# Four slots for tanh and difference, and the second output half spread over the gate stage

**Trace summary.** One profiled execution on the slowest core, in us unless ns is written; L12 is line 12 of the kernel. 1 busy time (PEld: TensorE's weight loads), 2 busy tenths in 40 slices (PEclk: granted clock), 3 DMA queues, 4 the chain that ended last, 5 costly groups with the idle time before them and its releaser, 6 DMA issues.

```text
span 2427.0 us, 42353 instructions; the slowest of 8 cores (2411.2 to 2427.0 us)
## 1 busy us (share of the span) xinstructions
PE 2141.1 (88%) x13410; PEld 1147.3 (47%) x13410; DVE 1682.8 (69%) x2852; ACT 761.1 (31%) x1474; POOL 516.0 (21%) x608
## 2 busy tenths in 40 slices
PE   3788887988898864398999999999999999999997
PEld 2456655655666532144444444444444444444443
DVE  3678787887877774466886766776766767728764
ACT  1467665666666651121210210211201201201100
POOL 0133334665656662000001001000000000000001
PEclk9899999999999986699999999999999999999998
DMA  9866664456666542422333423423333432222322
GB/s 287 216 198 213 198 214 146 143 182 182 182 188 187 188 135 94 145 92 105 130 137 116 157 87 122 149 99 118 139 105 104 156 105 105 104 72 106 119 70 104
DMA packets 91686, 345.77 MB, mean 142 GB/s; under 512 B 10704, under 2 KB 23376, under 8 KB 77136
## 3 DMA queue, kind: packets, MB, share of 16 engines
q1 hardware_dynamic: 63504, 285.83, 35.4%
q10 hardware_dynamic: 23040, 46.15, 5.0%
q0 software_dynamic: 4928, 11.08, 3.0%
HBM read 291.18 MB, written 62.91 MB: 146 GB/s over the span
## 4 chain that ended last, share of the span: by engine, by line
PE 65%; DVE 9%; DMA 8%; issue 6%; DVEq 5%; ACT 4%; POOL 2%; SPq 1%; ACTq 1%; POOLq 0%
PE ps L748 30%; PE ps L797 18%; PE ps L624 5%; PE ps L451 4%; DMA slab<-tff 3%; PE ps L462 2%; DMA y1d<-res 2%; DVE d L988 1%; ACT P L1342 1%; DVEq L1262 1%; DMA res<-xin 1%; DVEq L990 1%; DVEq L866 1%; DVE mx L1201 1%; POOL d L1529 1%
## 5 line engine op out<-in xcount | busy, mean ns | idle before, releaser
L748 PE MATMUL ps<-xqT,ring 128*128 128x512 bf16 x4096 | 905.5, 383 | 22.2 <-DVE inner L1179 20.8
L748 PEld LDWEIGHTS ps<-xqT,ring 128*128 128x128 fp8e4 x4096 | 402.3, 99 | 511.5 <-issue 46.4
L1478 ACT ACTIVATE sg<-ps,mcols 128x512 f32<-128x512 f32 x256 | 175.9, 687 | 1084.9 <-PE ps L748 999.4
L797 PE MATMUL ps<-ring,q 128*128 128x512 fp8e4 x2048 | 445.4, 379 | 1.8 <-ACT xqT L1460 1.8
L1179 DVE TENSOR_TENSOR inner<-sg,ps 128x512 f32<-128x512 f32 x256 | 174.9, 683 | 207.4 <-PE ps L748 206.4
L797 PEld LDWEIGHTS ps<-ring,q 128*128 128x128 bf16 x2048 | 200.0, 98 | 241.7 <-issue 4.6
L1205 DVE TENSOR_REDUCE pm<-inner 128x512 f32<-128x2048 f32 x56 | 206.4, 3685 | 2.8 <-DVE inner L1179 2.4
L1342 ACT ACTIVATE P<-ps,nmax 128x128 bf16<-128x128 f32 x512 | 146.3, 375 | 142.1 <-DVE nmax L867 142.1
L1599 POOL TENSOR_TENSOR yrs<-ymv,cols 128x1 f32<-128x1 f32 x32 | 7.0, 219 | 857.2 <-DVE ymv L1105 857.2
L1154 DVE TENSOR_TENSOR qt<-inner,sxbc 128x512 f32<-128x512 f32 x256 | 174.9, 684 | 3.8
L451 PE MATMUL ps<-xhT,wk 128*128 128x256 bf16 x1024 | 131.1, 288 | 47.5 <-ACT th L1384 42.1
(11 more groups left out here) (143 smaller groups left out, 2515.7 us busy)
## 6 DMA issues: line engine op xcount, KB each, us to landing
slab<-tff SPq DMA_DIRECT2D x192, 512.0 KB, 5.3
ring<-tape SPq DMA_DIRECT2D x96, 1024.0 KB, 4.8
res<-xin SPq DMA_DIRECT2D x32, 512.0 KB, 5.7
y1d<-res SPq DMA_DIRECT2D x32, 512.0 KB, 6.3
ys<-y1d SPq DMA_DIRECT2D x32, 512.0 KB, 7.3
y1nd<-ys ACTq DMA_DIRECT2D x32, 512.0 KB, 2.7
yb<-y1nd SPq DMA_DIRECT2D x32, 512.0 KB, 7.2
yout<-yb ACTq DMA_DIRECT2D x32, 512.0 KB, 2.7
```

The lines of the kernel that those rows point to most:

```text
L748: mm = e.matmul(pf(bs + og % 4), seg[:, ((og % 8) * 8 + k) * 128:((og % 8) * 8 + k + 1) * 128], A("xqT")[:, (i % 2) * 4096 + k * 512:(i % ...
L797: mm = e.matmul(pf(bk + t), A("q2")[:, kk * 512 + t * 128:kk * 512 + (t + 1) * 128], seg[:, (kk % 16) * 512:(kk % 16 + 1) * 512], start=(k ...
L1478: e.activation(A("sg")[:, (c % 2) * 512:(c % 2 + 1) * 512], pf(bank_s(i) + (2 * c) % 4), AF.Silu, scale=A("mcols")[:, 0:1]).then_inc(sm["a ...
```

**Starting point.**

| what | value |
|---|---|
| median of 3 runs | 2430.12 us (2428.44 to 2701.0) |
| the profiled execution, its own time | 2428.52 us |
| its span, slowest core | 2427.0 us (cores 2411.2 to 2427.0) |
| TensorE busy | 2141.1 us (88%) |
| VectorE busy | 1682.8 us (69%) |
| ScalarE busy | 761.1 us (31%) |
| GpSimd busy | 516.0 us (21%) |
| TensorE busy in 120 us, from 460 to 580 us (attention) | 105.77 us, granted clock 0.97 |
| TensorE busy in 167 us, from 1587 to 1754 us (second layer) | 163.47 us, granted clock 0.99 |

**Computes.**

```python
# x: (16, 2048, 1024)
def attn(x):
    q, k, v = split(x @ qkv_w + qkv_b)              # 16 heads of 64
    local = window_attention(q, k, v)               # a row sees the 128 before it
    rq = x @ rq_w + rq_b                            # 4 heads of 64
    rk, rv = split(pooled32(x) @ rkv_w + rkv_b)     # 64 means of 32 rows
    remote = softmax(mask(rq @ rk.T / 8)) @ rv @ rout_w + rout_b
    gate = sigmoid(local @ gl_w + remote @ gr_w)    # per row and head
    return (gate * local + (1 - gate) * remote) @ out_w + out_b

def ffn(x):                                         # ternary weights, 8-bit rows
    h = silu(bit(x, w_gate)) * bit(x, w_up)         # 1024 -> 4096
    return bit(h, w_down)                           # 4096 -> 1024

x = layernorm(x + attn(x))
x = layernorm(x + ffn(x))
```

**Change tried.**

`d` and `th` get four slots in place of two, so each tanh and difference waits for the mix of its own number one unit earlier. GpSimd takes all four differences in step 4. In step 2, and in `FILL`, the fourth query projection stands ahead of the four remote ones. In the second layer the finished tile's second output half goes to pairs 0, 7, 14 and 21 of the gate stage, its norms to 2, 9, 16 and 23, and its stores to 4, 11, 18 and 25; the transposes that reuse those banks wait for one quarter each, and the reload of the residual is issued at m = 6 in place of m = 3.

```diff
--- before.py
+++ after.py
@@ -48,7 +48,7 @@
 
 FILL = [[("o", 2, -2), ("o", 3, -2), ("q", 0, 1), ("at", 0, -1)],
         [("q", 1, 1), ("q", 2, 1), ("lpv", 0, -1)],
-        [("r", 0, -1), ("r", 1, -1), ("q", 3, 1), ("r", 2, -1), ("r", 3, -1), ("rkv", 0, 0)],
+        [("q", 3, 1), ("r", 0, -1), ("r", 1, -1), ("r", 2, -1), ("r", 3, -1), ("rkv", 0, 0)],
         [("lt", 1, -1), ("ls", 0, 0), ("rq", 0, 1), ("k", 0, 1)],
         [("g", 0, -1), ("g", 1, -1), ("g", 2, -1), ("g", 3, -1), ("k", 1, 1), ("k", 2, 1)],
         [("k", 3, 1), ("x", 0, 2), ("x", 1, 2), ("v", 0, 1)],
@@ -229,7 +229,7 @@
         ("wgl", 128, BF16), ("wgr", 128, BF16), ("xb", 2048, BF16), ("xhT", 4096, BF16),
         ("qT", 4096, BF16), ("kT", 4096, BF16), ("vT", 4160, BF16), ("P", 1536, BF16),
         ("PT", 1024, BF16), ("PTm", 2048, BF16), ("localQ", 2048, BF16), ("localT", 2048, BF16), ("mixT", 2048, BF16),
-        ("hr", 2048, BF16), ("d", 1024, F32), ("th", 1024, BF16), ("latoT", 512, BF16),
+        ("hr", 2048, BF16), ("d", 2048, F32), ("th", 2048, BF16), ("latoT", 512, BF16),
         ("rqT", 512, BF16), ("lsm", 512, F32), ("lp", 512, BF16), ("lattnT", 512, BF16),
         ("poolT", 1024, BF16), ("pools", 64, F32), ("rkbd", 256, BF16), ("rvbd", 256, BF16), ("res", 2048, F32),
         ("newer", 128, U8), ("latmask", 1024, BF16), ("valid", 2, F32), ("bcols", 28, F32),
@@ -403,7 +403,7 @@
                 if m == 2 and i >= 2:
                     for t in range(QG):
                         s_y1(e, i + 2, t)
-                if m == 3 and i >= 1:
+                if m == 6 and i >= 1:
                     s_res(e, i - 1)
             if i < 2:
                 for t in range(QG):
@@ -665,14 +665,11 @@
                     if old:
                         t_lpv(e, v - 1)
                 if j == 2:
-                    if old:
-                        t_r(e, v - 1, 0)
-                        t_r(e, v - 1, 1)
                     if new:
                         t_qk(e, "q", v + 1, 3)
                     if old:
-                        t_r(e, v - 1, 2)
-                        t_r(e, v - 1, 3)
+                        for i in range(4):
+                            t_r(e, v - 1, i)
                     if now:
                         t_rkv(e, v)
                 if j == 3:
@@ -725,7 +722,7 @@
         e.wait_ge(sm["v_yq"], QG * i + t + 1)
         bk = bank_o(i - 1) + t
         if i >= 3:
-            e.wait_ge(sm["v_e1"], QG * (i - 3) + QG)
+            e.wait_ge(sm["v_e1"], QG * (i - 3) + t + 1)
         for k in range(8):
             mm = e.transpose(pb(bk, k * 128, (k + 1) * 128),
                              A("xqTM")[:, t * 1024 + k * 128:t * 1024 + (k + 1) * 128],
@@ -982,10 +979,10 @@
             ALU.mult, ALU.add).then_inc(sm["v_r"], 1)
 
     def v_mix(e, u, i):
-        d = A("d")[:, (i % 2) * 512:(i % 2 + 1) * 512]
+        d = A("d")[:, i * 512:(i + 1) * 512]
         e.wait_ge(sm["g_d"], 4 * u + i + 1)
         e.wait_ge(sm["a_th"], 4 * u + i + 1)
-        e.scalar_tensor_tensor(d, A("th")[:, (i % 2) * 512:(i % 2 + 1) * 512], 1.0, d, ALU.add,
+        e.scalar_tensor_tensor(d, A("th")[:, i * 512:(i + 1) * 512], 1.0, d, ALU.add,
                                ALU.mult)
         e.drain()
         e.scalar_tensor_tensor(A("mixT")[:, i * 512:(i + 1) * 512], A("hr")[:, i * 512:(i + 1) * 512],
@@ -1181,10 +1178,10 @@
                             pf(bank_s(i) + (2 * c + 1) % 4), ALU.mult).then_inc(sm["v_in"], 1)
             if i >= 1 and c + 1 < 32:
                 v_qround(e, i - 1, c + 1, None)
-            if i >= 2 and c < QG:
-                v_half1(e, i - 2, c, bank_s(i - 1))
-            if i >= 2 and 2 <= c < 2 + QG:
-                v_norm(e, i - 2, c - 2)
+            if i >= 2 and c % 7 == 0 and c // 7 < QG:
+                v_half1(e, i - 2, c // 7, bank_s(i - 1))
+            if i >= 2 and c % 7 == 2 and c // 7 < QG:
+                v_norm(e, i - 2, c // 7)
             if c % 4 == 3:
                 v_amax(e, i, c)
             if i < 2:
@@ -1379,9 +1376,9 @@
 
     def a_th(e, u, i):
         e.wait_ge(sm["t_g"], 4 * u + i + 1)
-        if 4 * u + i >= 2:
-            e.wait_ge(sm["v_mix"], 4 * u + i - 1)
-        e.activation(A("th")[:, (i % 2) * 512:(i % 2 + 1) * 512], pf(fill_bank("g", i, u)),
+        if u >= 1:
+            e.wait_ge(sm["v_mix"], 4 * (u - 1) + i + 1)
+        e.activation(A("th")[:, i * 512:(i + 1) * 512], pf(fill_bank("g", i, u)),
                      AF.Tanh).then_inc(sm["a_th"], 1)
 
     def a_p1(e, k):
@@ -1477,8 +1474,8 @@
                 e.wait_ge(sm["v_in"], n - 1)
             e.activation(A("sg")[:, (c % 2) * 512:(c % 2 + 1) * 512], pf(bank_s(i) + (2 * c) % 4),
                          AF.Silu, scale=A("mcols")[:, 0:1]).then_inc(sm["a_silu"], 1)
-            if i >= 2 and 3 <= c < 3 + QG:
-                a_out_store(e, i - 2, c - 3)
+            if i >= 2 and c % 7 == 4 and c // 7 < QG:
+                a_out_store(e, i - 2, c // 7)
             if i + 1 < NTILE:
                 for t in range(QG):
                     if i < 2 and c == 9 + 6 * t:
@@ -1524,9 +1521,9 @@
     def g_diff(e, u, i):
         e.wait_ge(sm["a_lt"], 2 * u + 2)
         e.wait_ge(sm["v_r"], 4 * u + i + 1)
-        if 4 * u + i >= 2:
-            e.wait_ge(sm["v_mix"], 4 * u + i - 1)
-        e.tensor_tensor(A("d")[:, (i % 2) * 512:(i % 2 + 1) * 512],
+        if u >= 1:
+            e.wait_ge(sm["v_mix"], 4 * (u - 1) + i + 1)
+        e.tensor_tensor(A("d")[:, i * 512:(i + 1) * 512],
                         A("localT")[:, i * 512:(i + 1) * 512], A("hr")[:, i * 512:(i + 1) * 512],
                         ALU.subtract).then_inc(sm["g_d"], 1)
 
@@ -1580,11 +1577,8 @@
                     g_bias(e, v - 1, 0)
                     g_bias(e, v - 1, 1)
                 if j == 4 and old:
-                    g_diff(e, v - 1, 0)
-                    g_diff(e, v - 1, 1)
-                if j == 5 and old:
-                    g_diff(e, v - 1, 2)
-                    g_diff(e, v - 1, 3)
+                    for i in range(4):
+                        g_diff(e, v - 1, i)
                 if j == 6 and v + 3 < NU:
                     g_xb(e, v + 3)
                 if j == 7 and now:
```

**Outcome.** Run time went down by 1.6%.

| kernel | median | ratio to before | 95% interval |
|---|---|---|---|
| before | 2429.35 us | 1 | |
| changed | 2390.67 us | 0.9843 | 0.9823 to 0.9862 |

The change saves 1.6%, 39 us. Some executions of every kernel here take longer, with a lower granted clock on one die; the comparisons leave them out, and as the profiled execution of the changed kernel was such a one (die 0 at 0.945, die 1 at 0.959), it is read here on cores of die 1.

The account below looks back on a forecast made before the run. The prediction took TensorE to bound the kernel in both layers, with the change acting where it idles. 23 us in the attention and 16 us in the second layer sum to 39 us: 2430 - 39 = 2391 us, range 2364 to 2420 us.

Parts of the forecast that it names:

- The second layer, 16 us: Second layer, start of six gate stages: spreading the output half leaves 0.5 us of each 3.3 us wait, 16 us gained.
- The slots, 21 us: Attention: scores start earlier and about half of the 2.81 us before step 7's scores goes; 1.3 us a unit, 21 us.
- Much of the 42.1 us behind a tanh: Attention: much of the 42.1 us that projections wait for a tanh turns into a longer wait of the scores.
- The earlier query projection, 2 us of gain: Attention, step 2: hides part of the 9.1 us remote projections wait for input; with the slots' 21 us, 23 us together.
- The row of differences as the way to slower: Attention: four differences in a row on GpSimd hold up its selections and slow VectorE, 1.5 us a unit, 24 us: 2454 us.

**Why the prediction was right in its sum and wrong in two terms.**

The main cause is in the second layer: with the output half, statistics and norm of the finished tile spread over the gate stage, and nothing else changed, the kernel took 2405.53 us, 23 of the 39 us. The other 15 to 16 us are the attention's: four slots for tanh and difference, put on top of that, took 2384.56 us, 21 us less again, and the new order of step 2 with the row of differences together gave some 6 us of it back (2390.67 us).

The prediction was 2391 us, from 16 us in the second layer and 23 us in the attention. The runs gave 23 and 16 us. It met 2390.67 us by luck, since two misses of 7 us cancelled.

- *The second layer, 16 us: mechanism right, term too small.* It took the wait of some 3.0 us at the start of each of six stages, where VectorE finishes an old tile between two products, down to 0.5 us. The wait left is 0.80 us, at the pair where a half falls ahead of a maximum, as it said. But it priced only the idle time. After 2.97 us of idle the granted clock was 0.50, and the next 104 matmuls took 24.29 in place of 22.61 us. A stage so lost 4.65 us, and got back 3.85: 23 us for six. With the norms alone moved, the waits fell to between 1.6 and 2.0 us, the granted clock stayed at 1.00 behind them in most stages, and the ratio of the times was worth 16.5 us (12 to 21), where the idle time alone accounts for 7.8.
- *The slots, 21 us: the size held, the way it was made up didn't.* It took 1.3 us from each of 16 units: scores that start 1.2 us earlier because the third tanh no longer waits for the first mix, and half of a 2.81 us wait of the scores of step 7, the two together taken as 1.3 us. With the slots alone added, the kernel took 21 us less. But in the unit looked at the first of these was 0.5 us, and the second went whole. And the gain came mostly from the last seven units (354 to 358 us with the old attention, 338 to 343 us with the slots, over all cores), hardly from the first eight. That 16 times 1.3 us met it is luck. The chain was also longer than told: the held tanh delayed the copy of the probabilities behind it on ScalarE, that GpSimd's selection, that the third difference, and that the third mix. The slots of the difference had no part that shows: with tanh's slots alone the kernel took 2386.24 us, against 2384.56 us with both.
- *Much of the 42.1 us behind a tanh would stay: right, for other reasons.* It said that it would turn into a longer wait of the scores. The scores' wait shrank instead (57.9 to 43.7 us). What stayed, 33.9 us, is a wait for the first tanh of a unit, which never waited for a mix; in one unit followed through both kernels it is 2.15 us before and 2.16 us after. And beside the 6.9 us that went a new wait came, 8.4 us on the core compared and 1.4 to 8.7 us over all cores, of the values' product for VectorE's read-out of the key projection.
- *The earlier query projection, 2 us of gain: not there, and probably a loss.* It took the 9.1 us wait of the remote projections as something the query projection could hide. That wait went, but the fourth remote projection came to stand four places behind the query projection and waited for its bank: 21.3 us in all on one core. With the old order put back the kernel took 2387.34 us, 3 us less, which the intervals don't part; with the slots and the old place of the differences, the new order cost 5.6 us (2384.56 to 2390.20 us), and no run of the one kernel reached a run of the other.
- *The row of differences as the way to slower: small at most.* It put 24 us on it. With two of the four differences put back into step 5, the changed kernel stayed at 2390.20 us. With the old order kept, the kernel with the row took 2.8 us more than the one without (2387.34 and 2384.56 us), which the intervals don't part.

**What to carry to other kernels.**

A wait at the head of a dense matmul stage has two prices, the idle time and the slower clock behind it: compare the time of the same number of matmuls ahead of the wait and behind it, and halving the wait may give back the whole of the second price. Look at every core for this, since after a wait of 2.0 us one core of eight paid it and seven didn't. Where an engine is held by a buffer, look at what stands behind it in its queue, since that may be what the critical engine waits for. Where PSUM banks are dealt out in turn, moving a product ahead also moves whose bank the products four places later need, so count places before moving one.

**What the runs showed of the hardware.**

The fall of TensorE's clock after a wait of only 2.97 us was not expected: 0.50 for some 3 us in the middle of a stage that otherwise ran at 1.00. In the kernel before it cost 1.4 to 1.7 us in every stage behind a wait of 2.97 us or more, on all eight cores. The length of the wait alone doesn't decide: the first of the six stages waited 2.90 to 2.92 us on every core, and on cores 2, 3 and 6 its matmuls took 22.61 us all the same; after 1.97 to 2.01 us, with the norms alone moved, they took longer on one core of eight. After 1.55 to 1.63 us and after 0.80 us they did on none.

The mix on VectorE took 1.49 us (583.87 us, core 1 before) where GpSimd worked out a difference beside it, and 0.68 us (587.41 us) where GpSimd stood idle. This agrees with the Trainium skill, "GPSIMD Engine Reference", section 1, Specifications: the SBUF interfaces are shared, with contention for VectorE instructions that have two SBUF inputs.
